# Loading a streamed weight block as two column halves, each waited for separately

### What does this kernel compute?

```python
xn = _layernorm(x, axis=-1)
# recurrent part
u = einsum('bld,ed->ble', xn, W_in) + b_in
h_t = exp(lambda_log) * h_{t-1} + gamma * u_t
s = einsum('bld,ed->ble', h, W_out) + b_out + xn
# feed-forward part (wg, wu, wd: integer weights / 127)
gate = einsum('bsd,hd->bsh', xn, wg)
up   = einsum('bsd,hd->bsh', xn, wu)
f = einsum('bsh,dh->bsd', silu(gate) * up, wd)
return x + s * silu(f)
```

### What was edited?

Each 1 MB block is loaded by two transfers instead of one: first the 256 gate columns of every row, then the 256 up columns. The gate halves have three semaphores of their own. TensorE waits for the gate half of the block that it is about to use, and for the up half only after the first eight gate products of that block. It no longer waits for the block after it. The number of buffers, the point at which a buffer is released, and the order of the products stay as they were.

```diff
@@ def tensor_tile(k)
             for g in range(NGU):
                 G = (k - 1) * NGU + g
-                if g == 0:
-                    W("tensor", mark=("wgu", G))
-                if g + 1 < NGU:
-                    W("tensor", mark=("wgu", G + 1))
+                W("tensor", mark=("wguh", G))
                 for cc in range(2):
...
                             inc=None if kc < NK - 1 else "s_t",
                             mark=None if kc < NK - 1 else ("gmm", k, c))
+                    if cc == 0:
+                        W("tensor", mark=("wgu", G))
                     for kc in range(NK):
@@ def sync_tile(k)
                 dst = wgubuf[G % 3][:, :].rearrange("p (kc h) -> p kc h", h=512)
                 O("sync", lambda eng, s=src, d=dst: eng.dma_start(
-                    d, s), inc=("s_wgu0", "s_wgu1", "s_wgu2")[G % 3], n=16,
+                    d[:, :, 0:256], s[:, :, 0:256]),
+                    inc=("s_wgh0", "s_wgh1", "s_wgh2")[G % 3], n=16,
+                    mark=("wguh", G))
+                O("sync", lambda eng, s=src, d=dst: eng.dma_start(
+                    d[:, :, 256:512], s[:, :, 256:512]),
+                    inc=("s_wgu0", "s_wgu1", "s_wgu2")[G % 3], n=16,
                     mark=("wgu", G))
```

More of the change, by code:

```diff
@@ L124, in build_nc @@
               "s_wdf", "s_setg", "s_sets", "s_t", "s_v", "s_a", "s_g",
-              "s_xh0", "s_xh1", "s_xh2", "s_seta", "s_wgu2"):
+              "s_xh0", "s_xh1", "s_xh2", "s_seta", "s_wgu2",
+              "s_wgh0", "s_wgh1", "s_wgh2"):
         sems[s] = ctx.enter_context(nc.semaphore(s))
```

### Where does the old version spend its time?

How to read it: one execution, slowest core, us unless ns; L and a number is a source line. 1 busy time by engine, 2 the same in 40 slices (tenths; PEclk the granted TensorE clock), 3 DMA queues, 4 the chain that set the end, 5 groups by cost and what they waited for, 6 DMA issues and landing times.

```text
span 1359.4 us, 15889 instructions; the slowest of 8 cores (1346.9 to 1359.4 us)
## 1 busy us (share of the span) xinstructions
PE 1295.3 (95%) x6032; PEld 591.3 (43%) x6032; DVE 351.5 (26%) x566; ACT 289.3 (21%) x437; POOL 193.2 (14%) x198
## 2 busy tenths in 40 slices
PE   1889999999999999999999999999999999999997
PEld 1534445444454444444454444544445444454443
DVE  2223320333113340233302232032320334013322
ACT  3511123110231102311222112211123110231100
POOL 0100021300322003300032001220031200321002
PEclk9989999999999999999999999999999999999999
DMA  9964305662057410865127540474305742065201
GB/s 208 244 199 155 124 16 161 212 200 95 32 197 236 155 62 32 259 207 153 32 88 257 181 155 16 154 255 134 123 31 186 242 131 92 31 232 171 94 1 62
DMA packets 124798, 190.90 MB, mean 140 GB/s; under 512 B 3507, under 2 KB 101939, under 8 KB 124724
## 3 DMA queue, kind: packets, MB, share of 16 engines
q1 hardware_dynamic: 101524, 103.90, 24.3%
q0 software_dynamic: 23200, 85.99, 19.4%
HBM read 177.29 MB, written 16.78 MB: 143 GB/s over the span
## 4 chain that ended last, share of the span: by engine, by line
PE 91%; DMA 7%; issue 1%; DVE 0%; ACT 0%; ACTq 0%; POOL 0%; DVEq 0%; SPq 0%; POOLq 0%
PE pb L347 24%; PE pb L300 23%; PE pb L308 23%; PE pb L274 9%; PE pb L329 9%; DMA wgubuf<-wgu_t 5%; DMA winT<-win_t 2%; PE pb L255 2%; PE pb L324 1%; ACT xnb L236 0%; DVE hbT L474 0%; DVE xbuf L502 0%; DVE gslab L498 0%; ACTq L603 0%; ACT gslab L405 0%
## 5 line engine op out<-in xcount | busy, mean ns | idle before, releaser
L300 PE MATMUL pb<-xnbT,wgubuf 128*128 128x512 bf16 x1536 | 366.8, 382 | 21.8 <-DMA wgubuf<-wgu_t 17.0
L308 PE MATMUL pb<-xnbT,wgubuf 128*128 128x512 bf16 x1536 | 365.2, 381 | 0.0
L347 PE MATMUL pb<-wdfull,hbT 128*128 128x512 bf16 x1536 | 332.8, 379 | 0.0
L474 DVE SCALAR_TENSOR_TENSOR hbT<-pb,gslab 128x512 bf16<-128x512 f32 x192 | 132.1, 690 | 590.6 <-PE pb L308 426.3
L300 PEld LDWEIGHTS pb<-xnbT,wgubuf 128*128 128x128 bf16 x1536 | 149.7, 98 | 209.2 <-issue 34.2
L405 ACT ACTIVATE gslab<-pb 128x512 bf16<-128x512 f32 x192 | 113.9, 597 | 565.2 <-PE pb L300 501.9
L308 PEld LDWEIGHTS pb<-xnbT,wgubuf 128*128 128x128 bf16 x1536 | 151.1, 98 | 183.9 <-issue 4.8
L347 PEld LDWEIGHTS pb<-wdfull,hbT 128*128 128x128 bf16 x1536 | 150.3, 98 | 181.3
L544 POOL TENSOR_TENSOR gslab<-gslab,s_sb 128x512 bf16<-128x512 bf16 x60 | 69.2, 1153 | 839.3 <-ACT gslab L362 832.8
L274 PE MATMUL pb<-xnbT,winT 128*128 128x512 bf16 (+1 forms) x576 | 121.7, 372 | 0.5 <-DMA winT<-win_t 0.5
L329 PE MATMUL pb<-woutT,guT 128*128 128x512 bf16 x512 | 121.6, 380 | 0.0
(11 more groups left out here) (29 smaller groups left out, 244.8 us busy)
## 6 DMA issues: line engine op xcount, KB each, us to landing
wgubuf<-wgu_t SPq DMA_DIRECT2D x96, 1024.0 KB, 5.3
wdfull<-wd_t POOLq DMA_DIRECT2D x32, 1536.0 KB, 15.6
out<-xbuf POOLq DMA_DIRECT2D x32, 512.0 KB, 3.0
xbuf<-xe POOLq DMA_DIRECT2D x7, 2048.0 KB, 11.9
winT<-win_t POOLq DMA_DIRECT2D x2, 1024.0 KB, 15.8
xbuf<-xe SPq DMA_DIRECT2D x1, 2048.0 KB, 20.8
woutT<-wout_t POOLq DMA_DIRECT2D x1, 2048.0 KB, 21.2
xbuf<-xe SPq DMA_DIRECT2D x2, 512.0 KB, 8.3
```

Of the source, the lines that this page charges most:

```text
L300: O("tensor", lambda eng, g=g, cc=cc, kc=kc, gb=gb: eng.matmul(pb[gb][:, 0:512], wgubuf[g % 3][:, kc * 512 + cc * 128: kc * 512 + cc * 128 ...
L308: O("tensor", lambda eng, g=g, cc=cc, kc=kc, ub=ub: eng.matmul(pb[ub][:, 0:512], wgubuf[g % 3][:, kc * 512 + 256 + cc * 128: kc * 512 + 25 ...
L347: O("tensor", lambda eng, c=c, m=m, n=n: eng.matmul(pb[2 * m + n][:, 0:512], hbT[:, c * T + m * 128: c * T + m * 128 + 128], wdfull[:, c * ...
L474: O("vector", lambda eng, c=c: eng.scalar_tensor_tensor(hbT[:, c * T:(c + 1) * T], pb[3 + 2 * (c % 3)][:, 0:512], QINV, siluT[c % 2][:, :] ...
```

### How long did it take before?

| | us |
|---|---|
| median of 2 timed runs | 1441.22 (1386.35 to 1496.09) |
| profiled execution, its own time | 1360.99 |
| its span on the slowest core | 1359.4 |
| spans of the 8 cores | 1346.9 to 1359.4 |
| TensorE busy with products | 1295.3 (95%) |
| granted TensorE clock, mean, by core | 0.992 to 0.996 |

### What was predicted before the run?

The prediction took TensorE, busy for 95% of the span, to set the end. It summed 1359.4 - 17 - 5 + 4 to about 1341 us and predicted 1342 us, with a range of 1322 to 1400 us.

### Faster or slower?

Faster: a run takes 1.9% less time than it did.

| | before | after |
|---|---|---|
| median of timed runs, us | 1365.55 (10 runs) | 1338.03 (11 runs) |
| ratio, 95% interval | | 0.9813 [0.9798, 0.9828] |
| span of the profiled execution, slowest core, us | 1359.4 | 1335.0 |
| span, mean of the 8 cores, us | 1353.4 | 1331.4 |
| stops of TensorE for the streamed weights, mean of the 8 cores, us | 15.1 | 0.2 |

The kernel became 1.9% faster. In some executions the cores of a die show a lower clock and the run takes longer, whatever the kernel, as in both timed runs that were known ahead of the change (1386.35 and 1496.09 us); such runs count in the medians here and are left out of every ratio. The last row sums, for each core, the idle time of TensorE that ended with a landing of wgubuf (the buffers of the gate and up weights): 9.5 to 19.1 us before, 0 to 1.5 us after.

What follows compares the result with a forecast made beforehand.

Steps and rivals of the forecast that it cites:

- a move within 2%: Whole kernel: the measured time ends within 2% of the time before; given a chance of 0.47.
- faster by over 2%: Whole kernel: the measured time falls by more than 2%; given a chance of 0.33.
- a load then has 13.8 us instead of 6.9 us: Gate and up stage: without the wait for the next block, a load has two blocks, 13.8 us, before it is needed.
- the loads that took longer ran beside the down weights and x: Gate and up stage: TensorE's 17.0 us of waits are loads slower than 6.9 us, beside down weights and x.
- 17 us of stops: Gate and up stage: nearly all of TensorE's nine waits for weights, 17.0 us in all, should go.
- 5 us of slowed products: Products after the nine stops: they run slower after a wait; ending that was estimated to save 5 us.
- 4 us for the first blocks: First blocks: 4 us of the gain given back, because all the setup loads compete there.
- The price of smaller packets: Weight loads: 1 KB rows become 512 B, about 98,000 packets more, each expected to cost half of 52 ns.
- the strongest case for a slower end: Weight loads: 512 B packets also cost 52 ns, 6.7 us a block, 1465 us in all; slower by over 2% had 0.20.
- waiting by halves adds little: Gate and up stage: waiting for each half separately gains little, because the landing no longer binds; no size given.

### Why was the prediction right?

The main cause is the dropped wait for the next block. With that wait changed alone, and the weights still loaded in one piece, the kernel took 1334.25 us, 0.9814 [0.9782, 0.9846] of the time before, and the stops of TensorE for the streamed weights (its idle time that ended with the landing of such a load, 15.1 us a core before) vanished on all eight cores. The full change took 1338.03 us, 0.9813 [0.9798, 0.9828]. The forecast was 1342 us, and a move within 2% as the likeliest case. The time came within 4 us. The case held by a hair: 2% lies inside the interval, so that it came out this way and not as "faster by over 2%" is luck.

**The step "a load then has 13.8 us instead of 6.9 us" was right.** A block of 32 products lasts 6.9 us. With the old wait a load had one block's time between issue and need, with the new one it has two. When the new wait was kept and each load was issued one block later, the time went back to 1.0001 [0.9980, 1.0021] of before, with 11.2 us of stops a core. So the gain is that time, and not the place of the wait as such. Three buffers were there before too, but the early wait gave a load no more time than two would.

The Trainium skill, "DMA: Bandwidth & Descriptors", section "Rules for kernel authors", advises to issue a transfer early and to wait on its semaphore late; the runs above agree: the later wait took 1334.25 us against 1359.25 us of the kernel before, and with it the earlier issue 1334.25 us against 1359.28 us.

**The step "the loads that took longer ran beside the down weights and x" was right about x and not borne out for the down weights.** The kernel before with its loads of x cut to 64 KB from the third tile on had 3.7 us of stops a core instead of 15.1 us and took 0.9873 [0.9840, 0.9906] of the time, with the down weights loaded as before. In the traces of the unchanged kernel before, from the second tile on, 64 of the 97 weight loads with a load of x beside them took more than the 6.9 us of a block, and none of the ten that had only down weights beside them. Most down weights had landed by then: of one tile the last landed at 726.77 us on the slowest core, and the next load of gate and up weights was issued at 727.62 us. Whether x slows them in the core's own queues or in the memory that the cores share was not separated.

**The sum was some 6 us too small, most of it in one term.** It took 17 us of stops and 5 us of slowed products off the 1359.4 us of the slowest core and gave 4 us back for the first blocks: 18 us, where the span fell by 24.4 us.
- The stops went as forecast: 17.0 us on that core before, 0.2 us on the slowest after; 15.1 and 0.2 us as means.
- The 4 us for the first blocks was the mis-sized term. The stops of the first tile were 4.1 us a core before and 0.2 us after, where only one core has one, of 1.5 us. The trace before holds the reason: in the first tile a load issued at 74.19 us took 12.04 us and so landed at 86.23 us; TensorE had been idle for 5.57 us when it went on at 86.58 us. A wait one block (6.9 us) later would meet that load already landed.
- The slowed products were sized about right. The gate and up products were busy for 732.0 us on that core before and for 725.8 us on the same core after; the mean difference of the cores is 2.9 us.
- Not in the sum: a stop also ends the overlap of eight products with the next eight, which are busy for 1.89 us but start 1.73 us apart. That is 0.16 us a stop, an estimate of 1.5 us for nine stops.
- Not in the sum: the short waits of these products for VectorE, 3.6 us a core before and 2.0 us after. Why they shrank was not tried.

The lines behind the second point, from the chain of the kernel before that ended last (start us, us, what), and from TensorE's timeline:

```profile
74.19 12.04 DMA wgubuf<-wgu_t
```
```profile
86.58 3.57 PE L300 MATMUL pb<-xnbT,wgubuf 128*128 128x512 bf16 x8 [5.57 <-DMA wgubuf<-wgu_t]
```

**The price of smaller packets was half right.** A packet of 512 B was expected to take half of the time of 1 KB, and the strongest case for a slower end had it take the same 52 ns. It took 30.6 ns, 59%. That is far from the 6.7 us of engine time a block which that case needed: 2,048 x 30.6 ns / 16 = 3.9 us.

The Trainium skill, "DMA: Bandwidth & Descriptors", section "Specifications", gives 512 B as the least transfer for line rate. The trace agrees only in part: by bytes, 512 B packets moved at 0.85 of the rate of 1 KB packets.

**The step "waiting by halves adds little" was right, for a stronger reason than it gave.** The halves by themselves cost time. With the old wait and halves, two runs took 1388.36 and 1387.58 us beside 1359.25 us, and the stops doubled to 31.6 us a core. A block was then complete 6.1 us after its first issue in the median instead of 5.5 us with whole loads, close to the 6.9 us that it had, and 211 of 744 blocks took more than that instead of 110. In the full change the second block's time hides this, and nothing of it shows: 0.9813 with halves, 0.9814 without.

### What carries over to other kernels?

Count the time between the issue of a load and the wait for it, in blocks of the engine that uses it, and compare it with the slowest landings and not with the median: 5.3 us looked safe against 6.9 us, and the loads of 7 to 12 us made the stops. A wait for data that isn't needed yet can cost as much as having one buffer fewer: the early wait, and the late wait with loads issued one block later, took the same time (1.0001). Splitting a transfer made its first part early (4.5 us) and the whole late (some 6.4 us), so it can pay only where the first part is what is waited for; no run here shows a gain from it.

### What was not expected?

A stop costs more than its idle time, but not by a rule that its length alone gives. In the kernel before, the granted clock between 741 and 765 us was 0.93, around a stop of 2.34 us, and the eight products after that stop took 3.45 us instead of 1.89 us: most of them at 1.2 GHz, the lower of the two levels, instead of 2.4 GHz. After stops of 5.57 us and 6.83 us the eight took 3.57 us. In the run with loads issued one block later, eight products took 2.78 us after a stop of 2.01 us; with halves under the old wait, 1.89 us after stops of 2.04 and 2.91 us. What TensorE had done before each stop differs, and no run separated that. The lines of the last three, from TensorE's timelines (loads one block later, then halves under the old wait):

```profile
758.03 2.78 PE L297 MATMUL pb<-xnbT,wgubuf 128*128 128x512 bf16 x8 [2.01 <-DMA wgubuf<-wgu_t]
```
```profile
265.72 1.89 PE L303 MATMUL pb<-xnbT,wgubuf 128*128 128x512 bf16 x8 [2.04 <-DMA wgubuf<-wgu_t]
...
952.66 1.89 PE L303 MATMUL pb<-xnbT,wgubuf 128*128 128x512 bf16 x8 [2.91 <-DMA wgubuf<-wgu_t]
```

Splitting a load in two with only 6.9 us to land cost about 2.1% (1388 us in two runs, against 1359 us), with the same bytes moved.
